# One weighing instruction for a tile of sampled points, and a relu buffer for each half of the experts

## The edit

The two half buffers `wbuf[0]` and `wbuf[1]` become one, and one multiply (and, in the six tiles, one addition) covers all eight points; it waits for both halves of the tile before to be transposed, and signals both halves at once. `hid` gets a buffer for each half of the experts, and the one-off use of `wbuf[0]` as a relu buffer after the last sample goes. The relu then waits for the `down` before the last one. The transposed normalised queries `qnT` now lie in the memory of `qs`, which they are made from.

```diff
-        wbuf = [sb(f"wbuf{h}", [128, 4, PT // 2, C]) for h in range(2)]
+        wbuf = sb("wbuf", [128, 4, PT, C])
...
-        qnT = sb("qnT", [128, NQ])
+        qnT = qs[:, :, :].rearrange("p n d -> p (n d)")
...
-        hid = sb("hid", [128, 2, 4, F])
-        hid_end = wbuf[0][:, :, :, :].rearrange("p k s c -> p (k s c)").rearrange("p (a n f) -> p a n f", a=2, f=F)
+        hid = [sb(f"hid{h}", [128, 2, 4, F]) for h in range(2)]
...
# TensorE, sample_T
-                                      wbuf[h][:, k, 2 * q:2 * q + 2, :].rearrange("p s c -> p (s c)"), id_sb[:, :],
+                                      wbuf[:, k, 4 * h + 2 * q:4 * h + 2 * q + 2, :].rearrange("p s c -> p (s c)"), id_sb[:, :],
...
# TensorE, down
-                        last = mm(yb[a * C:(a + 1) * C, 0:128], w2[:, e * C:(e + 1) * C], (hid if sampled or h == 0 else hid_end)[:, a, n, :],
+                        last = mm(yb[a * C:(a + 1) * C, 0:128], w2[:, e * C:(e + 1) * C], hid[h][:, a, n, :],
...
# ScalarE, relu
-                same = 0 if sampled or 2 * g + h == 0 else 1
-                if past(i, 2 * S2, 2 * g + h - same):
-                    act.wait_ge(h_used, i * (2 * S2) + 2 * g + h - same)
-                to, bank = (hid[:, :, :, :], hb) if sampled or h == 0 else (hid_end, sa)
-                nc.scalar.activation(to.rearrange("p a n f -> p (a n f)"), bank[:, :], ACT.Relu).then_inc(h_relu, 1)
+                if past(i, 2 * S2, 2 * g + h - 1):
+                    act.wait_ge(h_used, i * (2 * S2) + 2 * g + h - 1)
+                nc.scalar.activation(hid[h][:, :, :, :].rearrange("p a n f -> p (a n f)"),
+                                     (hb if sampled or h == 0 else sa)[:, :], ACT.Relu).then_inc(h_relu, 1)
...
# VectorE, weigh
-                for h in range(2):
-
-                    if past(i, 2 * S2, 2 * g + h - 1):
-                        dve.wait_ge(sT_filled, i * (2 * S2) + 2 * g + h - 1)
-                    pts = slice(h * (PT // 2), (h + 1) * (PT // 2))
-                    wg = w4[par][:, t * PT + h * (PT // 2):t * PT + (h + 1) * (PT // 2), :, :].rearrange("p s a b -> p s (a b)")
-                    ins = tt(wbuf[h][:, :, :, :].rearrange("p k s c -> p s k c"),
-                             G[:, pts, :].rearrange("p s (k c) -> p s k c", c=C),
-                             wg.unsqueeze(3).to_broadcast([128, PT // 2, 4, C]), ALU.mult)
-                    if t in ROWS_FIRST:
-                        yield from link(ins)
-                        ins = tt(wbuf[h][:, 0:2, :, :], wbuf[h][:, 0:2, :, :], wbuf[h][:, 2:4, :, :], ALU.add)
-                    ins.then_inc(weighed, 1)
-                    yield
+
+                if past(i, 2 * S2, 2 * g):
+                    dve.wait_ge(sT_filled, i * (2 * S2) + 2 * g)
+                ins = tt(wbuf[:, :, :, :].rearrange("p k s c -> p s k c"), G[:, :, :].rearrange("p s (k c) -> p s k c", c=C),
+                         w4[par][:, t * PT:(t + 1) * PT, :, :].rearrange("p s a b -> p s (a b)")
+                         .unsqueeze(3).to_broadcast([128, PT, 4, C]), ALU.mult)
+                if t in ROWS_FIRST:
+                    yield from link(ins)
+                    ins = tt(wbuf[:, 0:2, :, :], wbuf[:, 0:2, :, :], wbuf[:, 2:4, :, :], ALU.add)
+                ins.then_inc(weighed, 2)
+                yield
```

More of the change, by code:

```diff
@@ L642, in up, with down @@
                 last.then_inc(h_filled, 1)
-            def down(i, g, h, sampled):
+            def down(i, g, h):
                 pe.wait_ge(h_relu, i * (2 * S2) + 2 * g + h + 1)
@@ L705, in body @@
                     if not first:
-                        down(i - 1, g, 0, not last)
+                        down(i - 1, g, 0)
                     next(side, None)
@@ L714, in body @@
                     if not first:
-                        down(i - 1, g, 1, not last)
+                        down(i - 1, g, 1)
                     next(attn, None)
```

## The computation

```python
# sampling: for each query 8 points, each a bilinear mean of 4 corners of the image
out = v00*(1-wx_)*(1-wy_) + v01*wx_*(1-wy_) + v10*(1-wx_)*wy_ + v11*wx_*wy_
keys   = einsum('bnpc,dc->bnpd', sampled, W_k)      # and values with W_v
attn   = softmax(einsum('bnhd,bnphd->bnhp', q, k) / sqrt(dh))
tok    = einsum('bnhp,bnphd->bnhd', attn, v)
# linear attention over the 1024 tokens of an image, with a residual
h = tok + linear_attention(layernorm(tok))
# experts: all 16 are computed, the best two are weighed
hid = relu(einsum('bsh,ehf->bsef', x, w1) + b1)
y   = einsum('bsef,efh->bseh', hid, w2) + b2
out = h + layernorm(x + sum_of_top2(gate * y))
```

## Where the time went without the edit

| | before |
|---|---|
| time, median of 3 runs | 3451.9 us (3451.36 to 3452.03) |
| profiled execution: its own time, its span | 3447.63 us, 3445.8 us |
| TensorE (PE) busy | 3102.2 us (90%) |
| VectorE (DVE) busy | 2793.6 us (81%), 4768 instructions |
| ScalarE (ACT) busy | 2122.0 us (62%) |
| GpSimd (POOL) busy | 2347.9 us (68%) |

### One profiled run, no edit

One profiled execution on the slowest core, in us unless ns is written; L12 is line 12 of the kernel. 1 busy time (PEld: TensorE's weight loads), 2 busy tenths in 40 slices (PEclk: granted clock), 3 DMA queues, 4 the chain that ended last, 5 costly groups with the idle time before them and its releaser, 6 DMA issues.

```text
span 3445.8 us, 90049 instructions
## 1 busy us (share of the span) xinstructions
PE 3102.2 (90%) x36896; PEld 2675.1 (78%) x36896; DVE 2793.6 (81%) x4768; ACT 2122.0 (62%) x4401; POOL 2347.9 (68%) x2052
## 2 busy tenths in 40 slices
PE   4466999999999999999999999999999999998988
PEld 3355878788787888888888888878788787877776
DVE  1258798888989889898988989898888979889973
ACT  2234766666576666667666666767666666766655
POOL 0377777677676767767676777767677777767700
PEclk9978999999999999999999999999999999999999
DMA  8693947658394765839476584948668494853300
GB/s 248 206 336 105 313 154 247 222 174 273 116 316 143 245 219 182 270 121 316 137 249 217 177 271 127 317 131 257 210 189 259 137 312 129 269 173 96 97 9 8
DMA packets 681990, 686.98 MB, mean 199 GB/s; under 512 B 76156, under 2 KB 599408, under 8 KB 665072
## 3 DMA queue, kind: packets, MB, share of 16 engines
q1 hardware_dynamic: 583280, 412.66, 38.8%
q0 software_dynamic: 98304, 268.57, 24.3%
HBM read 406.34 MB, written 274.73 MB: 198 GB/s over the span
## 4 chain that ended last, share of the span: by engine, by line
PE 53%; DVE 19%; ACT 10%; DMA 5%; SPq 4%; issue 4%; POOL 4%; DVEq 0%; POOLq 0%; ACTq 0%
PE hb L640 10%; PE yb L655 9%; PE sa L491 7%; PE hb L509 5%; ACT hid L956 5%; DMA img<-x_dram 5%; PE sa L425 5%; DVE wbuf L1085 4%; POOL gath L402 4%; DVE kv_sb L1085 3%; PE xt L425 3%; PE sa L449 2%; SPq L354 2%; PE cb L425 2%; PE cb L572 2%
## 5 line engine op out<-in xcount | busy, mean ns | idle before, releaser
L402 POOL DMA_INDIRECT gath<-corner_map,idx x2048 | 2347.7, 1146 | 929.0 <-issue 618.9
L1085 DVE TENSOR_TENSOR wbuf<-gath,w 128x1024 f32<-128x1024 f32 x512 | 615.4, 1222 | 156.9 <-PE sa L491 90.8
L956 ACT ACTIVATE hid<-hb 128x1024 f32<-128x1024 f32 x496 | 508.5, 1025 | 213.2 <-PE hb L640 209.7
L655 PE MATMUL yb<-hid,w 128*64 128x128 f32 x7936 | 550.4, 280 | 64.1 <-ACT hid L956 43.5
L640 PE MATMUL hb<-xgT,w 64*128 64x128 f32 x7936 | 569.9, 283 | 15.6 <-ACT kv_sb L752 14.4
L640 PEld LDWEIGHTS hb<-xgT,w 64*128 64x128 f32 x7936 | 489.6, 187 | 108.1 <-issue 104.8
L655 PEld LDWEIGHTS yb<-hid,w 128*64 128x64 f32 x7936 | 430.7, 137 | 145.7 <-ACT hid L956 96.6
L491 PE MATMUL sa<-id_sb,wbuf 128*128 128x128 f32 x3328 | 431.0, 281 | 22.7 <-DVE wbuf L1085 22.5
L425 PE MATMUL sa<-id_sb,img 128*128 128x128 f32 x2048 | 347.7, 296 | 92.8 <-DMA img<-x_dram 63.3
L491 PEld LDWEIGHTS sa<-id_sb,wbuf 128*128 128x128 f32 x3328 | 368.8, 143 | 52.0 <-issue 26.8
L752 ACT ACTIVATE rows<-sa 128x512 f32<-128x512 f32 x512 | 306.7, 599 | 162.1 <-PE sa L425 161.1
(11 more groups left out here) (197 smaller groups left out, 4163.8 us busy)
## 6 DMA issues: line engine op xcount, KB each, us to landing
corner_map<-rows SPq DMA_DIRECT2D x224, 1024.0 KB
img<-x_dram SPq DMA_DIRECT2D x128, 1024.0 KB
gath<-corner_map,idx POOLq DMA_INDIRECT x2048
corner_map<-rows SPq DMA_DIRECT2D x32, 960.0 KB
out_dram<-outb SPq DMA_DIRECT2D x32, 256.0 KB, 3.0
interp_sb<-interp_dram SPq DMA_DIRECT2D x1, 1024.0 KB, 9.1
w<-w_dram SPq DMA_DIRECT2D x1, 512.0 KB
w<-w_dram SPq DMA_DIRECT2D x2, 252.0 KB
```

The costliest lines, as they stand in the source:

```text
L402: pool.indirect_dma_start(gath[s][:, p, :], None, corner_maps[par].rearrange("y x c -> (y x) c"), bass.IndirectOffsetOnAxis(idx[par][:, g, ...
L655: last = mm(yb[a * C:(a + 1) * C, 0:128], w2[:, e * C:(e + 1) * C], (hid if sampled or h == 0 else hid_end)[:, a, n, :], start=(h == 0 and ...
L956: nc.scalar.activation(to.rearrange("p a n f -> p (a n f)"), bank[:, :], ACT.Relu).then_inc(h_relu, 1)
L1085: return V.tensor_tensor(out_, a, b, op)
```

## A guess before measuring

The prediction took TensorE, relayed by ScalarE, to set the pace over most of a step, with VectorE 19% of the chain. A 10 us VectorE gain less 1 us gave about -9 us, 3443 us, range 3425 to 3460.

## Timing with the edit

Change in run time: +1.1%.

The changed kernel took 3490.62 us (median of 3 runs, 3489.14 to 3492.81) against 3451.9 us: 1.0112 times as long, interval 1.0086 to 1.0138, or 39 us more. The profiled execution took 3492.81 us, its span was 3491.0 us.

The account below looks back on a forecast made before the run.

Parts of the forecast that it names:

- TensorE and VectorE set the pace: Over most of a step TensorE, relayed by ScalarE, sets the pace: 53% of the chain, VectorE 19%.
- the sum: Whole kernel: 10 us gained from VectorE, 1 us lost at pairs' first tiles, about -9 us, giving 3443 us.
- merging saves 0.15 us a multiply, 54 us of VectorE time in all: Weighing: one 2.29 us multiply replaces 2.44 us over 256 tiles, some 39 us; additions fall from 133 to 117 us.
- 19% of it, 10 us, comes back on the path: VectorE's chain share applied to its saved busy time of about 54 us: 10 us off the kernel's time.
- VectorE's wait for both halves costs nothing in the sum: Before weighing, VectorE waits for TensorE's transposes of both halves of the previous tile; no term was given to this.
- 1 us off for TensorE: At an image pair's first tile TensorE waits for the whole tile: a loss of 1 us.
- the case the other way: VectorE's waits before weighing: a hundred longer by 1 us, 20 to 30 us reaching attention, near 3465; slower given 0.18.
- the relu buffers and the shared memory cost nothing: Separate relu buffers give nothing, as ScalarE waits on the product into hb; queries sharing their source's memory should cost nothing.

## Looking back

### Why the prediction was wrong

**The main cause.** Making a tile's weighing one instruction cost 39 us (3490.6 against 3451.9 us) in two ways, about half each. First, the multiply became long (2.29 us instead of two of 1.22 us), and a gather of GpSimd that starts while it runs ends only 0.82 us after its end. So the mean gather took 1264 ns instead of 1146 ns, and GpSimd was 72% of the chain that ended last. Cutting the multiply in two, with all else of the change kept, brought the time from 3490.6 to 3472.0 us. Second, that instruction overwrites both halves of a tile, so it must wait until TensorE has transposed both halves of the tile before. Giving the two multiplies a wait for their own half as well brought 3472.0 down to 3455.2 us, not to be told from the kernel before (ratio 1.0007, interval 0.9991 to 1.0024).

**That TensorE and VectorE set the pace, and so only their rows count.** This is the step of the prediction that failed first. It was right for the chain of the kernel before, where GpSimd had 4%. But a chain shows what ended last, not how near the next engine is. GpSimd issued 128 gathers a pair at 1.146 us plus 0.3 us, 185 us of some 200, and beside its start it waited only about 11 us a pair for indexes and free buffers (181 us in all). The change lengthened each gather by 118 ns, 15 us a pair (241 us in all), more than those 11. No term of the sum spoke of gathers, although the page of the profile had their mean, 1146 ns, and the timeline showed 0.95 us for one that nothing held.

**That merging saves 0.15 us a multiply, 54 us of VectorE time in all.** The 54 us counted 39 for the multiplies and 15 for the additions. VectorE's busy time fell from 2793.6 to 2768.1 us, by 25.5. The means of single instructions include a tail that overlaps the next one: two multiplies in a row took 2.35 us on the timeline, one long one 2.29. What is saved there is 0.06 us, not 0.15. The Trainium skill, Perfetto Trace Analysis, section Optimizing Scalar/DVE Operations, puts VectorE's overhead for an instruction on SBUF at about 60 ns, and says that the profile shows about twice that because the second half overlaps with the next instruction; the trace agrees with its 0.06 us.

**That 19% of it, 10 us, comes back on the path.** Little of it was seen. Step 11 of a pair's 16 got shorter, from 16.4 to 16.1 us where TensorE's granted clock stayed at its upper level of 2.4 GHz, an estimated 5 us in all. With one gather in eight left out, so that GpSimd does not set the time, the changed kernel was still 31.6 us slower than the one before with the same gathers left out (3445.5 against 3413.9 us).

**That VectorE's wait for both halves costs nothing in the sum.** The sum took 1 us off for TensorE, which waits for the whole tile at a pair's first one. VectorE's wait stood only in the case the other way, as a hundred waits longer by 1 us that cost 20 to 30 us, and had little weight there. With two multiplies in a row it was worth 16.8 us. It is not a matter of many waits: VectorE's waits before weighing grew only from 90.8 to 150.4 us in the changed kernel. What counts is two places a pair, counting its 16 tiles as steps 0 to 15. (Steps 0 and 4 also began their weighing 0.5 us later, and kept their length.) At the start of steps 8 and 12 VectorE arrives early, weighs, and then has a full step of work; a start 0.4 to 0.9 us later puts off a result that ScalarE, working in order, waits for ahead of a copy that TensorE needs. With the wait for both halves steps 8 and 13 took 11.7 and 10.3 us instead of 11.3 and 9.9.

**That the relu buffers and the shared memory cost nothing.** Right: with them kept and the weighing by halves the kernel took 3453.5 us, ratio 1.0006 (0.9989 to 1.0023).

**What stays open.** The two costs do not simply add, and the granted clock moved with them: its mean was 0.975 in the changed kernel, 0.977 with the multiply cut in two, and 0.980 with the wait by halves, as in the kernel before. How much of each cost came by the clock was not separated, nor for the 31.6 us with seven gathers. With the wait kept and each half's multiply and addition interleaved with attention, the kernel took 3480.1 us, more than the 3472.0 us with both multiplies in a row; its mean gather was 1156 ns instead of 1130, and its runs spread from 3471 to 3497 us. The 8 us lie in its three runs with a granted clock of 0.968 to 0.973; the three at 0.975 to 0.978 took 3471 to 3475 us. Why the clock fell more in them is open. Weighing as a whole ahead of attention lengthens step 1 by 0.7 us a pair, which the total did not show. One long multiply without the wait was not run, since it rewrites both halves.

### What to carry to other kernels

Before making an instruction longer, ask who is held while it runs: an engine with 4% of the chain can be 11 us in 200 from setting the period. Merging two instructions also merges their waits; look for the places where the engine arrives early and then has a full step of work, since there the later of two waits is paid in full. What merging saves is read from two instructions in a row on the timeline, not from twice the mean of one.

### What the runs showed of the hardware that was not expected

An indirect gather issued by GpSimd is held by a VectorE multiply of two operands in SBUF for the rest of that multiply: it ends 0.82 us after the multiply's end, and 2.88 us after its start instead of 0.95 in one case of the changed kernel. There all 255 gathers that started 0.05 us or more into a weighing multiply, and over 0.13 us before its end, were held so, while the 39 that started within its first 0.03 us took 0.95 us. The hold falls faster than the length: 400, 167 and 48 us in all with one, two and four instructions for the same product. VectorE instructions with one operand hold nothing: with the multiply cut in two, 326 gathers started inside a `TENSOR_REDUCE` (counted in the same way) and none took over 0.96 us, as this one:

```profile
1265.64 1.22 DVE L1228 TENSOR_REDUCE mx<-ek 128x1 f32<-128x1024 f32 x1
1265.71 0.95 POOL L401 DMA_INDIRECT gath<-corner_map,idx  x1 [0.30 <-issue]
```

The Trainium skill, SBUF — State Buffer, section Who interferes with whom, says that a VectorE instruction with two SBUF inputs contends with a GpSimd instruction that reads SBUF; the traces agree, if the gather's read of its index list is that read, which no run here isolates.

Leaving out one gather in eight made the kernel before 38 us faster (3451.7, measured beside it, to 3413.9), though GpSimd had only 4% of its chain; steps 6 and 11 were shorter by 1.2 and 0.6 us. The 0.6 us are the granted clock: step 11 took 18.0 us with a fall of the clock to its lower level, 1.2 GHz, and 16.4 us without one, with all gathers and with seven, and the clock fell in it in 6 of pairs 3 to 13 before and in 2 with seven gathers. In step 6 TensorE waits for image loads, in all 63.3 us before and 44.5 us with seven gathers. With all the gathers and the changed kernel's multiply in four instructions, this wait was 43.6 us and step 6 as short (12.7 against 12.9 us), so lighter DMA traffic is not needed for it; by what path gathers put off image loads was not followed.
